# Reordering one step of the windowed image attention on one Trainium2 core

## The diff under test

The results stay the same; the order of a step and one output path differ. (1) TensorE: the first two spreads of a pair's weights (`both=0`) move from the start of the next step to the end of its own, behind the query projection and around the next pair's second key chunk; the third value chunk is projected right behind the scores; the output projection moves from the start of the step to behind the third spread; the two sums of squares come earlier and the pixel means later. (2) The pixel means go into `p_w` instead of `p_stat`. (3) The window means are added to the projected output on TensorE by a new matmul with identity/16, and ScalarE writes the finished tokens with the bias; the VectorE operation that did the sum (`token_done`) and the buffer `out_b` are gone. (4) ScalarE follows the new order: the query's centring and the second square now come behind the exponential of the scores and ahead of the conversion to `w_hi`. (5) GpSimd makes `w_lo` ahead of `q_norm`, formerly behind it. VectorE's order is otherwise unchanged.

```diff
+    put("window_mean", np.eye(P) / WIN)
...
-        out_b = sb("out_b", [P, IMG_T])
...
+                    def spread(unit, both, smp):
+                        wait(pe, s["wide_copied"], 4 * unit + 2 * both + smp)
                         for part in (w_hi, w_lo):
...
-                    if prev:
-                        pe.wait_ge(s["parts_done"], g)
-                        spread(0, 0)
-                    if out:
-                        pe.wait_ge(s["reduced"], 4 * (g - 1))
-                        pe.wait_ge(s["q_copied"], g + 1 if cur else PAIRS)
-                        wait(pe, s["out_biased"], g - 2)
-                        for par in range(2):
-                            for smp in range(2):
-                                last = mm(p_q[C * smp:C * smp + C, IMG_T + WH * par:IMG_T + WH * par + WH], proj[:, C * par:C * par + C],
-                                          agg[:, smp, :].rearrange("p (q col row) -> p q row col", q=NP, row=2), start=True, stop=True,
-                                          tile_position=(0, C * smp))
-                        last.then_inc(s["proj_ready"], 1)
                     if cur:
-                        pe.wait_ge(s["qk_done"], 4 * g + 1)
-                        project(p_kv[0], n.wk, u, 2, "k_ready")
-                    if prev:
-                        spread(0, 1)
-                    if cur:
-                        pe.wait_ge(s["qk_done"], 4 * g + 2)
-                        project(p_kv[1], n.wk, u, 3, "k_ready")
+                        for p in (2, 3):
+                            pe.wait_ge(s["qk_done"], 4 * g + p - 1)
+                            project(p_kv[p % 2], n.wk, u, p, "k_ready")
...
                     if prev:
-                        spread(1, 0)
+                        pe.wait_ge(s["wv_done"], 4 * (g - 1) + 1)
+                        project(p_kv[0], n.wv, uv, 2, "v_ready")
+                        spread(g - 1, 1, 0)
+                    if out:
+                        pe.wait_ge(s["reduced"], 4 * (g - 1))
+                        pe.wait_ge(s["q_copied"], g + 1 if cur else PAIRS)
+                        wait(pe, s["tokens_made"], g - 2)
+                        mm(p_q[:, second_cols], K("window_mean"), sums[:, (u + 2) % 4, :], start=True, stop=True)
+                        for par in range(2):
+                            for smp in range(2):
+                                last = mm(p_q[C * smp:C * smp + C, IMG_T + WH * par:IMG_T + WH * par + WH], proj[:, C * par:C * par + C],
+                                          agg[:, smp, :].rearrange("p (q col row) -> p q row col", q=NP, row=2), start=False, stop=True,
+                                          tile_position=(0, C * smp), skip_group_check=True)
+                        last.then_inc(s["proj_ready"], 1)
+                    if nxt:
+                        wait(pe, s["scored"], g + 1)
+                        square_sums(0)
+                    if prev:
+                        spread(g - 1, 1, 1)
...
-                        wait(pe, s["out_biased"], g - 1)
+                        wait(pe, s["tokens_made"], g - 1)
...
-                        pe.wait_ge(x_in[un], 16 * (i_n + 1))
-                        wait(pe, s["scored"], g + 1)
-                        for par in range(2):
-                            for p in range(NP):
-                                last = mm(p_stat[32 * p:32 * p + 32, :], mean32[:, 32 * par:32 * par + 32], window_order(xs[:, un, chunk(p, par)]),
-                                          start=(par == 0), stop=(par == 1), tile_position=(0, 32 * p))
-                        last.then_inc(s["mean_ready"], 1)
-                        pe.wait_ge(s["cent_copied"], g + 2)
-                        mm(p_q[:, second_cols], K("average"), q_square[:, :], start=True, stop=True).then_inc(s["q_var_ready"], 1)
-                    if prev:
-                        spread(1, 1)
-                        pe.wait_ge(s["wv_done"], 4 * (g - 1) + 1)
-                        project(p_kv[0], n.wv, uv, 2, "v_ready")
-                    if nxt:
-                        pe.wait_ge(s["mean_sq_done"], g + 2)
-                        square_sums(0)
                     if prev:
                         pe.wait_ge(s["wv_done"], 4 * (g - 1) + 2)
                         project(p_kv[1], n.wv, uv, 3, "v_ready")
                     if nxt:
-                        pe.wait_ge(s["q_normed"], g + 2)
-                        mm(p_q[:, first_cols], n.wq[:, :], q_norm[:, :], start=True, stop=True).then_inc(s["q_ready"], 1)
+                        wait(pe, s["wide_copied"], 4 * g)
+                        wait(pe, s["mean_sq_done"], g + 1)
+                        for par in range(2):
+                            for p in range(NP):
+                                last = mm(p_w[32 * p:32 * p + 32, 0:CHUNK], mean32[:, 32 * par:32 * par + 32], window_order(xs[:, un, chunk(p, par)]),
+                                          start=(par == 0), stop=(par == 1), tile_position=(0, 32 * p))
+                        last.then_inc(s["mean_ready"], 1)
+                        pe.wait_ge(s["cent_copied"], g + 2)
+                        mm(p_q[:, second_cols], K("average"), q_square[:, :], start=True, stop=True).then_inc(s["q_var_ready"], 1)
+                        square_sums(1)
...
                         project(p_kv[0], n.wk, un, 0, "k_ready")
-                        square_sums(1)
+                        pe.wait_ge(s["q_normed"], g + 2)
+                        mm(p_q[:, first_cols], n.wq[:, :], q_norm[:, :], start=True, stop=True).then_inc(s["q_ready"], 1)
+                    if cur:
+                        pe.wait_ge(s["parts_done"], g + 1)
+                        if nxt:
+                            pe.wait_ge(s["mean_sq_done"], g + 2)
+                        spread(g, 0, 0)
+                    if nxt:
                         if prev:
                             pe.wait_ge(s["wv_done"], 4 * (g - 1) + 4)
                         elif cur:
                             pe.wait_ge(s["qk_done"], 4 * g + 4)
                         project(p_kv[1], n.wk, un, 1, "k_ready")
+                    if cur:
+                        spread(g, 0, 1)
...
+                    def widen(unit, both, smp):
+                        act.wait_ge(s["wide_ready"], 4 * unit + 2 * both + smp + 1)
+                        wait(act, s["reduced"], 4 * (unit - 1) + 2 * both + 2)
...
-                    if prev:
-                        widen(0, 0)
-                    if out:
-                        act.wait_ge(s["proj_ready"], g - 1)
-                        wait(act, s["token_done"], g - 2)
-                        A(out_b[:, :], p_q[:, second_cols], ACT.Identity, bias=n.pb[:, :]).then_inc(s["out_biased"], 1)
-                    if prev:
-                        widen(0, 1)
                     if nxt:
                         act.wait_ge(x_in[un], 16 * (i_n + 1))
                         square(0)
-                        act.wait_ge(s["cent_ready"], g + 2)
-                        wait(act, s["q_normed"], g + 1)
-                        A(q_cent[:, :], p_q[:, first_cols], ACT.Copy, scale=1.0 / WIN)
-                        A(q_square[:, :], p_q[:, first_cols], ACT.Square, scale=1.0 / WIN).then_inc(s["cent_copied"], 1)
                     if prev:
-                        widen(1, 0)
+                        widen(g - 1, 1, 0)
+                    if out:
+                        act.wait_ge(s["proj_ready"], g - 1)
+                        A(n.tokens[:, 4 * i + u - 2, 0:IMG_T], p_q[:, second_cols], ACT.Identity, bias=n.pb[:, :]).then_inc(s["tokens_made"], 1)
                     if cur:
                         act.wait_ge(s["below_done"], g + 1)
                         wait(act, s["ex_rstd_done"], g)
                         wait(act, s["total_done"], g)
                         A(ex[:, :], score[:, :], ACT.Exp).then_inc(s["exp_done"], 1)
+                    if prev:
+                        widen(g - 1, 1, 1)
                     if nxt:
-                        act.wait_ge(s["mean_ready"], g + 2)
-                        wait(act, s["var_done"], g + 1)
-                        A(mean_sq[:, :], p_stat[:, :], ACT.Square).then_inc(s["mean_sq_done"], 1)
-                    if prev:
-                        widen(1, 1)
-                    if nxt:
-                        act.wait_ge(s["q_var_ready"], g + 2)
-                        A(q_square[:, :], p_q[:, second_cols], ACT.Ln, bias=K("eps")).then_inc(s["q_log_done"], 1)
-                        act.wait_ge(s["q_log_done"], g + 2)
-                        A(q_square[:, :], q_square[:, :], ACT.Exp, scale=-0.5).then_inc(s["q_rstd_done"], 1)
+                        act.wait_ge(s["cent_ready"], g + 2)
+                        wait(act, s["q_normed"], g + 1)
+                        A(q_cent[:, :], p_q[:, first_cols], ACT.Copy, scale=1.0 / WIN)
```

(66 more changed lines are left out.)

## The program it belongs to

```python
def _L0_tok_ref(features, ln_q_w, ln_q_b, Wq, ln_kv_w, ln_kv_b, Wkv, proj_w, proj_b, conv_stride, num_heads):
    ...
    x = features.reshape(b, c, h, s, w, s)
    reduce_feats = x.mean((3, 5)).reshape(b, c, hw).transpose(0, 2, 1)
    unf = x.transpose(0, 1, 2, 4, 3, 5).reshape(b, c, hw, n).transpose(0, 2, 3, 1)
    q = _ln(reduce_feats, ln_q_w, ln_q_b) @ Wq.T
    q = q.reshape(b, hw, num_heads, d).transpose(0, 2, 1, 3)
    kv = _ln(unf, ln_kv_w, ln_kv_b) @ Wkv.T
    kv = kv.reshape(b, hw, n, 2, num_heads, d).transpose(3, 0, 4, 1, 2, 5)
    k, v = (kv[0], kv[1])
    attn = jax.nn.softmax(jnp.einsum('bhpd,bhpnd->bhpn', q * scale, k), axis=-1)
    aggre = jnp.einsum('bhpn,bhpnd->bhpd', attn, v)
    aggre = aggre.transpose(0, 2, 1, 3).reshape(b, hw, c)
    return reduce_feats + aggre @ proj_w.T + proj_b
...
    h = _L0_tok_ref(x, ..., 4, 8)
    h = jnp.concatenate([h, _L0_txt_ref(...)], axis=1)
    h = h + _L0_attn_ref(_layernorm(h, axis=-1), ...)
    h = h + _L0_ffn_ref(_layernorm(h, axis=-1), ...)
```

## Baseline

| what | value |
|---|---|
| time, median of 3 runs | 2021.02 us (2018.97 to 2022.57) |
| the profiled execution: its time / its span | 2019.63 us / 2016.9 us |
| granted TensorE clock over the span, mean | 0.932 of full speed |
| TensorE busy | 1680.1 us (83%) |
| VectorE busy | 1493.2 us (74%) |
| ScalarE busy | 1120.3 us (56%) |
| GpSimd busy | 1061.1 us (53%) |
| first and last start of the key products (`qk`) | 295.7 and 961.7 us |

### Profiler output for the unedited kernel

How to read it: one execution, slowest core, us unless ns; L and a number is a source line. 1 busy time by engine, 2 the same in 40 slices (tenths; PEclk the granted TensorE clock), 3 DMA queues, 4 the chain that set the end, 5 groups by cost and what they waited for, 6 DMA issues and landing times. The chain is left out here.

```text
span 2016.9 us, 42253 instructions
## 1 busy us (share of the span) xinstructions
PE 1680.1 (83%) x12394; PEld 1007.3 (50%) x12395; DVE 1493.2 (74%) x4270; ACT 1120.3 (56%) x1836; POOL 1061.1 (53%) x1228
## 2 busy tenths in 40 slices
PE   4888748899899899899578988888872899999997
PEld 2555522222222222222156766666751778888886
DVE  5999937989888998898537777767772556666664
ACT  2888845556556555655366666656651344444443
POOL 0000036656656656655003666656666477777776
PEclk9888879999999999999789999999985999999999
DMA  7555711322222322221200000000001322222221
GB/s 166 133 130 128 216 42 42 126 85 97 111 83 83 125 83 97 111 83 43 42 1 5 30 28 30 27 25 29 28 31 35 65 65 61 67 70 71 68 61 31
DMA packets 117622, 143.92 MB, mean 71 GB/s; under 512 B 16462, under 2 KB 103361, under 8 KB 113296
## 3 DMA queue, kind: packets, MB, share of 16 engines
q1 hardware_dynamic: 101136, 123.34, 21.6%
q0 software_dynamic: 16384, 19.37, 3.0%
HBM read 101.69 MB, written 45.09 MB: 73 GB/s over the span
## 5 line engine op out<-in xcount | busy, mean ns | idle before, releaser
L1784 POOL DMA_INDIRECT out_h<-y,x_rows x320 | 315.0, 984 | 140.7 <-issue 93.3
L1013 POOL TENSOR_TENSOR tree<-xs 128x1024 f32<-128x1024 f32 x64 | 155.4, 2428 | 255.0 <-POOLq L75 252.5
L1729 ACT ACTIVATE act<-p_h 128x512 f32<-128x512 f32 x160 | 95.6, 597 | 249.9 <-PE p_h L1687 249.9
L1529 POOL DMA_INDIRECT pages<-rows,place_i x192 | 194.9, 1015 | 67.6 <-issue 67.3
L1761 DVE SCALAR_TENSOR_TENSOR hid<-p_h,x_rows,act 128x128 f32<-128x128 f32 x640 | 180.2, 344 | 37.2 <-ACT act L1729 31.9
L1711 PE MATMUL p_y<-w,hid_t 128*128 x1280 | 177.0, 279 | 20.8 <-issue 19.4
L741 PE MATMUL p_kv<-xs,wk 64*64 64x512 f32 x1024 | 153.0, 668 | 48.4 <-DVE qk L952 48.3
L937 DVE TENSOR_TENSOR w_wide<-p_kv,w_wide 128x1024 f32<-128x1024 f32 x128 | 155.8, 1221 | 37.5 <-ACT w_wide L866 25.6
L1687 PE MATMUL p_h<-w,xt 128*128 x1280 | 169.9, 274 | 12.5 <-DVE hid L1761 9.4
L952 DVE TENSOR_TENSOR qk<-p_kv,qs 128x1024 f32<-128x1024 f32 x128 | 153.3, 1217 | 34.4 <-PE p_kv L741 34.4
L1711 PEld LDWEIGHTS p_y<-w,hid_t 128*128 128x128 f32 x1280 | 155.5, 190 | 38.9 <-issue 38.6
(11 more groups left out here) (288 smaller groups left out, 4079.7 us busy)
## 6 DMA issues: line engine op xcount, KB each, us to landing
xs<-in_x SPq DMA_DIRECT2D x32, 2048.0 KB, 8.1
pages<-pad SPq DMA_DIRECT2D x16, 1320.0 KB, 9.2
x_rows<-pages SPq DMA_DIRECT2D x160, 132.0 KB
out_h<-y,x_rows POOLq DMA_INDIRECT x320, 2.1
ids<-in_ids SPq DMA_DIRECT2D x16, 256.0 KB, 5.4
pos<-in_pos SPq DMA_DIRECT2D x16, 256.0 KB, 3.4
pages<-rows,place_i POOLq DMA_INDIRECT x192, 2.3
raw<-in_w SPq DMA_DIRECT2D x4, 512.0 KB, 8.3
```

Of the source, the lines that this page charges most:

```text
L1013: G.tensor_tensor(tree1[:, :].rearrange("p (y rowx) -> p y rowx", rowx=128), halves[:, rows, 0, :], halves[:, rows, 1, :], ALU.add).then_i ...
L1529: G.indirect_dma_start(out=n.pages, out_offset=bass.IndirectOffsetOnAxis(ap=place_i[:, (u - 8) % 4, r:r + 1], axis=0), in_=rows[:, (u - 8) ...
L1784: nc.gpsimd.indirect_dma_start(out=out_rows, out_offset=bass.IndirectOffsetOnAxis(ap=rows[:, uo, j, ROW_NO:ROW_NO + 1], axis=0), in_=y[:, ...
```

## Measured

The edit cost 4.3% of the run time.

The changed kernel took 2108.84 us (median of 4 runs, 2102.23 to 2111.08) against 2020.8 us before: 1.043 times as long, 95% interval 1.0405 to 1.0456, some 88 us more. The profiled execution took 2107.72 us, its span is 2105.9 us, the mean granted clock 0.92.

A forecast was written before the change was run, and what follows sets the result against it. Neither TensorE nor VectorE was taken as saturated in the image attention; most of VectorE's 0.71 us saving ends waiting for the query, leaving 0.1 to 0.4 us per step, 3 to 13 us over 32 steps: 2014 us, range 1988 to 2036.

The forecast's parts named there:

- the query's chain: Image attention, GpSimd and ScalarE work up to the query's copy: lengthened by w_lo (1.35 us) and a later w_hi.
- the quicker alternation: Image attention: two spreads leave the stretch of alternating keys and products, so 0.1 to 0.4 us saved per step.
- The named way to a slower kernel: Image attention: ScalarE's queue delays the query, overshooting by 0.5 us a step, ending at 2037 us; chance of slower 0.35.
- The late query: Image attention: the query, ready later, loses 3.3 to 4 us of its slack before the key products.
- The slack of 3.8 us: Image attention: time from the query's copy at 612.77 to its first use at 616.61, taken as spare.
- VectorE comes free earlier but then waits for the query: Image attention: VectorE is free about 0.7 us earlier per step, but most of that saving ends waiting for the query.

## Afterwards

### Why the prediction was wrong

The forecast was 2014 us, likely somewhat faster; the kernel took 2109 us, 4.3% slower, far outside the range of 1988 to 2036 us.

**The step that failed: moving the output projection was taken as free.** The prediction counted what left the stretch of alternating keys and products (TensorE makes a key chunk, VectorE multiplies it by the query), and followed the query's chain; the projection's new place had no term in its sum, and it did not ask who waits for the projection. VectorE does: the first sum over windows of a pair overwrites the only `agg` buffer and therefore waits for the projection that reads the pair before. Moved from the start of the step to behind the scores, a value chunk, a spread and the window means, the projection ended when VectorE had been free for 3.48 us. In its old place it had ended 8 us before VectorE came to that sum. In the changed kernel VectorE waited there 31 times, for 105.7 us in all (first line: duration in ns, min/median/max, first and last start):

```profile
L943 DVE TENSOR_REDUCE agg<-w_wide x128: 1208/1220/1364, 321.7 to 1083.9; 128x64 f32<-128x1024 f32 x128
its engine sat idle before it (us, times) until:
  PE p_q L796: 105.7, 31
```

This is the main cause of the measured outcome. Two runs show it from both sides: with two `agg` buffers and the changed order otherwise kept, the kernel took 1997 us, 112 us less; and the kernel before, with its output projection (and the copy of its result on ScalarE) moved behind the scores and nothing else, took 2072 us, 2.7% more than without. In the first, every reordering of the change is still there.

How 112 us come of it is read from the steps. Each of the 32 steps has one clamp of the variance, in which VectorE sets its negative values to zero, right ahead of the first key product. A step is taken here from the start of one clamp to the start of the next, and these are the 28 steps from the third clamp to the thirty-first, sorted by whether the granted clock, to two digits, stayed at 1.00 in them. "PSUM clamp" is the clamp written so that it reads one of its operands from PSUM:

| kernel | steps at clock 1.00, mean | steps in which it fell, mean | mean of all 28 |
|---|---|---|---|
| before | 16, 20.9 us | 12, 22.2 us | 21.4 us |
| before, projection late | 4, 22.3 us | 24, 23.6 us | 23.4 us |
| changed | 8, 23.8 us | 20, 25.1 us | 24.7 us |
| changed, two `agg` buffers | 28, 21.0 us | none | 21.0 us |
| changed, two `agg` buffers, PSUM clamp | 28, 20.1 us | none | 20.1 us |

For example, two steps of the changed kernel, then one with two buffers (us, busy us of each engine, clock, DMA):

```profile
604.31:627.63 23.32, 19.65 (x152) 5.13 (x152) 19.31 (x20) 12.92 (x17) 13.25 (x11) 1.00 0.25 90
627.63:652.78 25.15, 21.74 (x149) 5.25 (x148) 20.03 (x20) 13.34 (x17) 12.63 (x11) 0.86 0.20 70
...
602.72:623.70 20.98, 19.61 (x152) 5.17 (x150) 19.76 (x20) 12.89 (x17) 13.25 (x11) 1.00 0.28 100
```

The single buffer costs 2.8 us a step where the clock stays up, 78 us for the 28 steps; the 20 steps with a fallen clock took 1.3 us more still, 25 us. Together that is 103 of the 107 us by which the stretch of the key products differs (757.3 against 650.0 us). That the clock fell because of the waits was not tested by itself; with the second buffer it did not fall in any of these steps. The changed kernel's stretches around one such fall, of which the third is for the greater part at the lower of the two levels, 1.2 of 2.4 GHz:

```profile
616.00:629.00 13.00, 10.68 (x85) 3.08 (x84) 11.89 (x13) 8.10 (x13) 6.44 (x5) 1.00 0.44 156
629.00:642.00 13.00, 9.81 (x78) 2.52 (x74) 9.20 (x9) 5.81 (x7) 6.84 (x6) 1.00 0.01 5
642.00:650.00 8.00, 7.78 (x44) 1.80 (x44) 7.21 (x9) 4.87 (x6) 2.73 (x3) 0.58 0.15 29
```

TensorE had been busy 9.81 of 13 us, with 2.06 us of standing still at the end, when the clock fell. With two buffers TensorE was busy 93.04 of 100 us (600 to 700 us) and the clock stayed at 1.00. The Trainium skill, page "TensorE: Matmul & The Clock Gate", section "What's actually happening", has it that the engine's default is the throttled state and that activity releases it; these two stretches agree with that. The busy share of a long stretch does not settle it, though: in the changed kernel with the clamp on two SBUF operands TensorE was busy only 83.33 of 100 us between 400 and 500 us, and the clock stayed at 1.00 there too.

**A second cost had no term in the sum: the clamp of the variance.** It took 2.41 us on average between 500 and 700 us instead of 0.90, because it now starts up to 0.9 us behind the first operation of GpSimd's sum tree, which takes 2.36 us, and ends only 0.28 us behind it; before, it met the last 0.6 us of a shorter GpSimd operation. The first key product stands right behind the clamp. With a clamp that reads one operand from PSUM, which took 0.69 us each time, the changed kernel fell from 2109 to 2079 us, and the one with two `agg` buffers from 1997 to 1969 us. The second comparison has the narrower runs and no step with a fallen clock, so the slow clamp costs some 28 us, 0.9 us a step, less than the 1.4 us by which the clamp became shorter there (median), since the query then becomes the next wait.

**Right in direction, but hidden in the changed kernel: the quicker alternation.** 0.1 to 0.4 us a step was forecast. The wait ahead of the key products went from 34.4 us in the kernel before to 7.0 us in the one with two buffers, 0.9 us a step, and that ahead of the weighted multiplies from 25.6 to 14.4 us for ScalarE; the removed token operation, 0.71 us, is gone. Yet at full clock a step with two buffers was no shorter than before (21.0 against 20.9 us), as the slow clamp takes the gain; what makes it faster than the kernel before goes with the clock, which fell in 12 of 28 steps before, 1.3 us longer each, and in none here. Only with the PSUM clamp as well is a step shorter at full clock, 20.1 us: 0.8 us, of which 0.2 is the clamp itself.

**The named way to a slower kernel: sized about right, but covered by the slow clamp.** The late query was to use up its slack and overshoot by 0.5 us a step. The slack of 3.8 us was read from the start of the query's copy; from its end at 613.23 to the key products at 616.61 it is 3.4 us. Measured against the start of the clamp, the copy ended 2.6 us ahead of it before (median) and 1.4 us behind it in the changed kernel (0.9 us with two buffers), so the query lost 3.5 to 4.0 us, where 3.3 to 4 was forecast. With a clamp of 0.9 us VectorE would then have waited for it; an estimate from these rows is 0.6 us a step. But the clamp held VectorE longer than that:

```profile
604.31 1.82 DVE L988 TENSOR_SCALAR score<-score 128x512 f32<-128x512 f32 x1
604.40 0.47 ACT L910 ACTIVATE qs<-p_q,bq 128x256 f32<-128x256 f32 x1 [1.68 <-PE p_q L838]
...
606.05 2.34 DVE L952 TENSOR_TENSOR qk<-p_kv,qs 128x1024 f32<-128x1024 f32 x2
```

So the step "VectorE comes free earlier but then waits for the query" did not come about: in the changed kernel VectorE waited for the query once, 1.9 us in all. With the short clamp on PSUM it does wait, for 17.0 us with one buffer and for 10.9 us with two. The late query is not what made the changed kernel slower.

### What to carry to other kernels

Before an instruction is moved later, list every wait on its semaphore, on all engines, and ask for each how long ago that engine will be done with its work; a wait that protects a buffer from being overwritten can cost nothing in the old place and show in no row of the old profile, as here. If the consumer of a single buffer moves behind the next producer, give it a second buffer with it: here 1 KB a partition turned 4.3% slower into 1% faster. And read an engine's program order ahead of the critical result: the idle VectorE had a finished score to read, but a waiting instruction stood before it. And compare steps at the same clock: what looks like the gain of a quicker order can be a clock that no longer falls.

### What the runs showed of the hardware that was not expected

A VectorE operation on SBUF alone can be held by a GpSimd operation that started just before. The clamp, 128x512 in fp32, took 0.43 us at its shortest, 0.90 us median in the kernel before and 2.58 us median in the changed kernel, where the tree's first operation of 2.36 us started up to 0.9 us before it:

```profile
602.80 0.73 POOL L1036 TENSOR_TENSOR q_norm<-q_cent,q_square 128x256 f32<-128x256 f32 x1
603.49 2.36 POOL L1009 TENSOR_TENSOR tree<-xs 128x1024 f32<-128x1024 f32 x1
603.58 0.30 PEld L838 LDWEIGHTS p_q<-q_norm,wq 128*128 128x128 f32 x2 [1.10 <-POOL q_norm L1036]
...
604.31 1.82 DVE L988 TENSOR_SCALAR score<-score 128x512 f32<-128x512 f32 x1
```

Here it started 0.82 us into the tree and ended at 606.13, 0.28 us behind the tree's end at 605.85. It is so throughout: in 30 of the 32 steps of the changed kernel, and in 30 of the 32 of the kernel before, a GpSimd operation was running when the clamp started, and the clamp ended 0.28 or 0.29 us behind that operation's end. In the other two steps of each it took 0.43 us; in three of these four no GpSimd operation was running at its start, and in the fourth one that ended 0.08 us later. In the form with two SBUF operands it took up to 2.89 us and ended 0.55 us behind the tree in 30 of 32 steps; in the form with one operand from PSUM it took 691 to 693 ns in all 32 steps, in 30 of them with the tree running beside it. The Trainium skill, page "SBUF — State Buffer", section "SBUF: two separate sides", says that a VectorE operation in a two-port performance mode or with two SBUF inputs and a GpSimd operation take a shared pair of ports for the whole instruction, and that whoever comes second blocks. The traces agree for the form with two SBUF operands, which was held, and for the one with an operand from PSUM, which was not; the form with one SBUF operand was held in the same way, and no trace here shows the mode in which it ran.
